# The first attention in one pass: norms by GpSimd powers in pairs of tiles, rings for whole-sequence copies, one tanh of 256 columns, context rows loaded once

## The diff under test

The three blocks become one loop over the tiles, written out without hardware loops. A tile passes through it at fixed lags (scores at step 2, exponential at 5, products with the weights at 6, tanh and blend at 7, addition into `x` at 8).

- The layer norm moves to ScalarE (one Identity with scale and shift, written once, into a ring of 10). Transposed tiles have a ring of 10, scores a ring of 6. The second copy of the normed and of the transposed tile is gone.
- The norms are taken on GpSimd, for two tiles at a time: add, power 0.5, add, power -1, each of 77x2, waiting for one another.
- The gate's weights and bias are halved once, so that one tanh of 256 columns serves both parts.
- The blend is now apart = xn - h and both = xn + h on GpSimd, blend = tanh(gate/2) * apart on VectorE, mix = blend + both on GpSimd, and VectorE adds mix with half the gate factor into `x`.
- The context rows are loaded once, in four transfers among the first loads; the sums of squares of them move to the routing block of the first mixture, behind its exponential.

The diff (what is taken away is cut to "..."; it stands in full above):

```diff
@@ -132,6 +132,9 @@
             for half in range(2):
                 tiles = slice(half * NT // 2, (half + 1) * NT // 2)
                 sp.dma_start(g.x[:, tiles, :], io["x"][:, tiles, :]).then_inc(g.x_in[half], 16)
+            for i in range(NT // 8):
+                sp.dma_start(g.ctx_rows[:, i * 8:(i + 1) * 8, :], io["ctx"][i * 8:(i + 1) * 8].rearrange("n s d -> s n d")
+                             ).then_inc(g.ctx_rows_in[i], 16)
             for name in ("L0a", "L0f"):
                 for dst, src in g.loads[name]:
                     sp.dma_start(dst, src).then_inc(g.weights_in[name], 16)
@@ -253,239 +256,223 @@
 def l0_attention(nc, g, io):
...
+    TURN, SCORE, WEIGH, JOIN, MIX, ADD = 1, 2, 5, 6, 7, 8
+    N2, EPS, SMOOTH = 2 * D, 1e-8, 9.0
+    ROOT, XS, AS, DEN = 4, 10, 6, slice(T, T + 1)
     with ExitStack() as ctx:
...
+        m = Memory(nc, ctx, "a0")
+        xn, xT = m.sb("xn", [P, XS, D]), m.sb("xT", [P, XS, T])
         ctxT = m.sb("ctxT", [P, 4, S])
...
+        tenth, attn = m.sb("tenth", [S, 2, T]), m.sb("attn", [S, AS, T])
+        junk, ex = m.sb("junk", [S, 2, T]), m.sb("ex", [S, 2, T])
+        norm, nine = m.sb("norm", [S, NT]), m.sb("nine", [S, NT])
+        numT, rden = m.sb("numT", [P, 2, T]), m.sb("rden", [P, NT])
+        za, z, h = m.sb("za", [P, 2, N2]), m.sb("z", [P, 2, N2]), m.sb("h", [P, 2, N2])
+        apart, both, blend, mix = (m.sb(k, [P, 2, D]) for k in ("apart", "both", "blend", "mix"))
+        half_gate = m.sb("half_gate", [P, 1])
+        consts, ones = m.sb("consts", [S, 4]), m.sb("ones", [S, 1])
+        pT, pS = m.ps("pT"), m.ps("pS")
+        pN, pA, pB = ([m.ps(f"{k}{i}") for i in range(2)] for k in ("pN", "pA", "pB"))
         ctx_in = [m.sem(f"ctx_in{i}") for i in range(4)]
...
+        (ready, halved, normed, turned, copied, scored, taken, leaked, squared, rooted, exped, weighed, num_copied, inverted,
+         begun, based, joined, summed, tanhed, parted, united, blended, mixed, added) = (m.sem(k) for k in (
+             "ready", "halved", "normed", "turned", "copied", "scored", "taken", "leaked", "squared", "rooted", "exped",
+             "weighed", "num_copied", "inverted", "begun", "based", "joined", "summed", "tanhed", "parted", "united", "blended", "mixed", "added"))
         block = ctx.enter_context(nc.Block())
         @block.sync
         def _(sp):
...
+            for n in range(NT):
+                if n >= 4:
+                    sp.wait_ge(scored, n - 3)
+                sp.dma_start(ctxT[:, n % 4, :], io["ctxT"][n]).then_inc(ctx_in[n % 4], 16)
+        @block.gpsimd
+        def _(pool):
+            pool.memset(consts[:, 0:1], EPS / SMOOTH ** 2).then_inc(ready, 1)
+            pool.memset(consts[:, 1:2], 0.5).then_inc(ready, 1)
+            pool.memset(consts[:, 2:3], EPS / SMOOTH).then_inc(ready, 1)
+            pool.memset(consts[:, 3:4], -1.0).then_inc(ready, 1)
+            pool.memset(ones[:, :], 1.0).then_inc(ready, 1)
+            pool.wait_ge(ready, 5)
+            for t in range(SCORE, NT + MIX):
+                k = t - MIX
+                if 0 <= k < NT:
+                    pool.wait_ge(tanhed, k + 1)
+                    if k >= 2:
+                        pool.wait_ge(blended, k - 1)
+                    pool.tensor_tensor(apart[:, k % 2, :], xn[:, k % XS, :], h[:, k % 2, 0:D], ALU.subtract
+                                       ).then_inc(parted, 1)
+                    if k >= 2:
+                        pool.wait_ge(mixed, k - 1)
+                    pool.tensor_tensor(both[:, k % 2, :], xn[:, k % XS, :], h[:, k % 2, 0:D], ALU.add
+                                       ).then_inc(united, 1)
+                n = t - SCORE - 1
+                if 0 <= n < NT and n % 2:
+                    pair = n // 2
+                    v, r = norm[:, n - 1:n + 1], nine[:, n - 1:n + 1]
+                    pool.wait_ge(squared, n + 1)
+                    pool.tensor_tensor(v, v, consts[:, 0:1].broadcast_to([S, 2]), ALU.add).then_inc(rooted, 1)
+                    pool.wait_ge(rooted, pair * ROOT + 1)
+                    pool.tensor_tensor(v, v, consts[:, 1:2].broadcast_to([S, 2]), ALU.pow).then_inc(rooted, 1)
+                    pool.wait_ge(rooted, pair * ROOT + 2)
+                    pool.tensor_tensor(v, v, consts[:, 2:3].broadcast_to([S, 2]), ALU.add).then_inc(rooted, 1)
+                    pool.wait_ge(rooted, pair * ROOT + 3)
+                    pool.tensor_tensor(r, v, consts[:, 3:4].broadcast_to([S, 2]), ALU.pow).then_inc(rooted, 1)
+                if 0 <= k < NT:
+                    pool.wait_ge(blended, k + 1)
+                    pool.wait_ge(united, k + 1)
+                    if k >= 2:
+                        pool.wait_ge(added, k - 1)
+                    pool.tensor_tensor(mix[:, k % 2, :], blend[:, k % 2, :], both[:, k % 2, :], ALU.add
+                                       ).then_inc(mixed, 1)
+        @block.scalar
+        def _(act):
+            for t in range(NT + MIX):
+                n = t - MIX
+                if 0 <= n < NT:
+                    act.wait_ge(summed, n + 1)
+                    if n >= 2:
+                        act.wait_ge(united, n - 1)
+                        act.wait_ge(blended, n - 1)
+                    act.activation(h[:, n % 2, :], z[:, n % 2, :], ACT.Tanh).then_inc(tanhed, 1)
+                n = t - TURN
+                if 0 <= n < NT:
+                    act.wait_ge(turned, n + 1)
+                    if n >= XS:
+                        act.wait_ge(joined, n - XS + 1)
+                    act.copy(xT[:, n % XS, :], pT[:, 0:T]).then_inc(copied, 1)
+                n = t - WEIGH
+                if 0 <= n < NT:
+                    act.wait_ge(rooted, (n // 2 + 1) * ROOT)
+                    if n >= 2:
+                        act.wait_ge(weighed, n - 1)
+                    act.activation(ex[:, n % 2, :], attn[:, n % AS, :], ACT.Exp, scale=nine[:, n:n + 1]
+                                   ).then_inc(exped, 1)
+                n = t - SCORE
+                if 0 <= n < NT:
+                    act.wait_ge(scored, n + 1)
+                    if n >= 2:
+                        act.wait_ge(leaked, n - 1)
+                    act.mul(tenth[:, n % 2, :], pS[0:S, 0:T], 0.1).then_inc(taken, 1)
+                n = t - SCORE - 1
+                if 0 <= n < NT:
+                    act.wait_ge(leaked, n + 1)
+                    if n >= 2:
+                        act.wait_ge(squared, n - 1)
+                    act.activation(junk[:, n % 2, :], attn[:, n % AS, :], ACT.Square, scale=1.0 / SMOOTH,
+                                   accum_out=norm[:, n:n + 1]).then_inc(squared, 1)
+                n = t
+                if n < NT:
+                    if n >= XS:
+                        act.wait_ge(united, n - XS + 1)
+                    act.activation(xn[:, n % XS, :], g.x[:, n, :], ACT.Identity, scale=g.rstd[:, n:n + 1],
+                                   bias=g.shift[:, n:n + 1]).then_inc(normed, 1)
+                n = t - WEIGH
+                if 0 <= n < NT:
+                    act.wait_ge(weighed, n + 1)
+                    if n >= 2:
+                        act.wait_ge(joined, n - 1)
+                    act.copy(numT[:, n % 2, :], pN[n % 2][:, 0:T]).then_inc(num_copied, 1)
         @block.tensor
         def _(pe):
...
+            pe.wait_ge(ready, 5)
+            for t in range(NT + MIX):
+                n = t - TURN
+                if 0 <= n < NT:
+                    pe.wait_ge(normed, n + 1)
+                    if n >= 1:
+                        pe.wait_ge(copied, n)
+                    pe.transpose(pT[:, 0:T], xn[:, n % XS, :], g.ident[:, :]).then_inc(turned, 1)
+                n = t - SCORE
+                if 0 <= n < NT:
+                    pe.wait_ge(ctx_in[n % 4], n // 4 * 16 + 16)
+                    pe.wait_ge(copied, n + 1)
+                    if n >= 1:
+                        pe.wait_ge(leaked, n)
+                    pe.matmul(pS[0:S, 0:T], ctxT[:, n % 4, :], xT[:, n % XS, :], start=True, stop=True
+                              ).then_inc(scored, 1)
+                n = t - JOIN
+                if 0 <= n < NT:
+                    if n == 0:
+                        pe.wait_ge(g.weights_in["L0a"], 16 * len(g.loads["L0a"]))
+                        pe.wait_ge(halved, 3)
+                    if n >= 2:
+                        pe.wait_ge(based, n - 1)
+                    pe.matmul(pA[n % 2][:, 0:N2], xT[:, n % XS, :], g.w_l0[:, 0, :], start=True, stop=True
+                              ).then_inc(begun, 1)
+                    pe.wait_ge(num_copied, n + 1)
+                    if n >= 2:
+                        pe.wait_ge(summed, n - 1)
+                    pe.matmul(pB[n % 2][:, 0:N2], numT[:, n % 2, :], g.w_l0[:, 1, :], start=True, stop=True
+                              ).then_inc(joined, 1)
+                n = t - WEIGH
+                if 0 <= n < NT:
+                    pe.wait_ge(g.ctx_rows_in[n // 8], 16)
```

(148 more changed lines are left out.)

## What the kernel has to compute

```python
def _L0_xattn_ref(query, context, W_lin, b_lin, W_gate, b_gate, smooth):
    def l2norm(x, axis):
        norm = jnp.sqrt(jnp.sum(x * x, axis=axis, keepdims=True) + EPS) + EPS   # EPS = 1e-08
        return x / norm
    attn = jnp.einsum('bsd,bqd->bsq', context, query)
    attn = jax.nn.leaky_relu(attn, negative_slope=0.1)
    attn = l2norm(attn, axis=2)
    a = jax.nn.softmax(jnp.swapaxes(attn, 1, 2) * smooth, axis=2)
    weighted_ctx = jnp.einsum('bqs,bsd->bqd', a, context)
    cat = jnp.concatenate([query, weighted_ctx], axis=2)
    h = jnp.tanh(cat @ W_lin + b_lin)
    g = jax.nn.sigmoid(cat @ W_gate + b_gate)
    return query * g + h * (1.0 - g)

x = x + jnp.tanh(g_xattn[0]) * _L0_xattn_ref(_layernorm(x), ctx_1024, ..., 9)
x = x + jnp.tanh(g_ffn[0]) * _L0_ffn_ref(_layernorm(x), ...)
... # six more parts, each on _layernorm(x)
```

## The kernel as it stood

| what | value |
|---|---|
| time, median of 3 (lowest to highest) | 1650.9 us (1649.86 to 1653.83) |
| time of the profiled execution | 1658.52 us |
| its span in the trace | 1656.7 us |
| granted TensorE clock, mean | 0.854 of full |
| busy, share of the span: TensorE / VectorE / ScalarE / GpSimd | 79% / 56% / 42% / 35% |

### Its profile

One profiled execution on the slowest core, in us unless ns is written; L12 is line 12 of the kernel. 1 busy time (PEld: TensorE's weight loads), 2 busy tenths in 40 slices (PEclk: granted clock), 3 DMA queues, 4 the chain that ended last, 5 costly groups with the idle time before them and its releaser, 6 DMA issues. The chain is left out here.

```text
span 1656.7 us, 44366 instructions
## 1 busy us (share of the span) xinstructions
PE 1309.7 (79%) x15172; PEld 1026.7 (62%) x15172; DVE 930.6 (56%) x2887; ACT 700.9 (42%) x1976; POOL 578.6 (35%) x788
## 2 busy tenths in 40 slices
PE   4676867999982699489997399998499999863664
PEld 2554755777761599478785177776277777662342
DVE  6596993455457433347765655555455555467321
ACT  4663533555521534134452455554144444334321
POOL 0001422111106655156530433330765553000586
PEclk9998986999975699858995589999599999955798
DMA  3102100000010488311101144552111000130132
GB/s 94 24 17 87 46 1 10 10 7 6 4 40 13 123 245 233 93 41 45 42 23 51 38 134 145 145 143 78 36 28 25 23 21 10 61 119 4 29 43 34
DMA packets 106213, 98.27 MB, mean 59 GB/s; under 512 B 35726, under 2 KB 81614, under 8 KB 105292
## 3 DMA queue, kind: packets, MB, share of 16 engines
q1 hardware_dynamic: 91788, 74.21, 15.4%
q0 software_dynamic: 14272, 22.04, 6.6%
HBM read 75.01 MB, written 19.92 MB: 57 GB/s over the span
## 5 line engine op out<-in xcount | busy, mean ns | idle before, releaser
L962 DVE TENSOR_REDUCE a_nmax<-a_pS 128x8 f32<-128x616 f32 x128 | 102.2, 798 | 129.5 <-PE a_pS L806 122.9
L929 ACT ACTIVATE a_exT<-a_pST 77x2048 f32<-77x2048 f32 x64 | 119.9, 1873 | 60.8 <-PE a_pST L835 60.8
L983 DVE RECIPROCAL a_over<-a_pO 128x128 f32<-128x128 f32 x64 | 61.3, 958 | 97.1 <-PE a_pO L849 39.0
L830 PE MATMUL a_pST<-a_qT,a_kS 32*77 32x128 f32 x2048 | 109.1, 281 | 0.0
L791 POOL TENSOR_TENSOR a_kS<-a_kT,a_quad 128x308 f32<-128x308 f32 x64 | 44.8, 700 | 180.4 <-ACT a_xT L915 167.9
L2174 POOL DMA_INDIRECT m2e_xg<-rows,m_index x71 | 67.1, 945 | 115.1 <-PE m2e_pX L2211 109.3
L806 PE MATMUL a_pS<-a_kS,a_qT 32*128 32x308 f32 x512 | 100.4, 468 | 6.3 <-POOL a_kS L791 3.7
L835 PE MATMUL a_pST<-a_nT,a_pick_s 32*77 32x128 f32 x2048 | 104.4, 273 | 0.0
L2280 DVE SCALAR_TENSOR_TENSOR m2e_tanh_h<-m2e_tanh_h,m2e_pU 128x512 f32<-128x512 f32 x71 | 48.8, 687 | 84.9 <-ACT m2e_first L2259 84.9
L2224 PE MATMUL m2e_pU<-m2e_xT,m2e_w_up 128*128 128x128 f32 x568 | 85.6, 296 | 0.0
L2257 ACT ACTIVATE m2e_tanh_h<-m2e_pU,m_parity 128x512 f32<-128x512 f32 x71 | 48.8, 687 | 83.2 <-PE m2e_pU L2224 83.2
(11 more groups left out here) (524 smaller groups left out, 3644.3 us busy)
## 6 DMA issues: line engine op xcount, KB each, us to landing
m1e_w_up<-in_up SPq DMA_DIRECT2D x71, 256.0 KB
m2e_w_up<-in_up SPq DMA_DIRECT2D x71, 256.0 KB
results<-m1e_y SPq DMA_DIRECT2D x71, 64.0 KB
results<-m2e_y SPq DMA_DIRECT2D x71, 64.0 KB
a_ctxT<-in_ctxT SPq DMA_DIRECT2D x64, 38.5 KB, 1.8
g_x<-in_x SPq DMA_DIRECT2D x2, 1024.0 KB, 6.8
g_down_swiglu<-in_down SPq DMA_DIRECT2D x2, 1024.0 KB, 7.7
g_down<-in_down SPq DMA_DIRECT2D x1, 2048.0 KB, 10.1
```

Of the source, the lines that this page charges most:

```text
L830: pe.matmul(pST[0:S, q, j * T:(j + 1) * T], group(kS, q)[:, d.v, j, :], group(qT, q)[:, d.v, :], start=True, stop=False)
L929: act.activation(exT[:, d.two, :].rearrange("s (q x) -> s q x", q=G), pST[0:S, :, :], ACT.Exp, scale=float(W) ** -0.5).then_inc(exped, 1)
L962: return dve.tensor_reduce(to, pS[:, :, 0:J * S].rearrange("p q (j s) -> p q j s", s=S), AX.X, ALU.max, negate=True).then_inc(maxed, 1)
L983: dve.reciprocal(over[:, :], pO[:, TOTAL]).then_inc(divided, 1)
```

## Measured

Change in run time: -1.1%.

The changed kernel takes 1632.7 us (median of 4, 1627.4 to 1640.9) against 1651.3 us before, a ratio of 0.989 with a 95% interval of 0.984 to 0.994.

What follows compares the result with a forecast made beforehand. GpSimd was to limit the first attention's joined loop: 32 steps of 2.8 us (90 us) plus about 12 us filling and draining, 102 us instead of 125, a gain of 23; kernel 1629 us, range 1612 to 1643.

Steps and rivals of the forecast that it cites:

- The stage's length: First attention: predicted at 102 us instead of 125, a gain of 23 us.
- 2.8 us per tile: Joined loop of the first attention: 2.6 to 3.0 us per tile, 2.8 in the middle.
- GpSimd's chain of norms: Joined loop: two additions and two powers per pair of tiles, with waits 1.8 to 2.6 us per pair.
- the price of a power of two columns: Norms on GpSimd: a two-column power put between 0.57 and 0.96 us, from 0.574 for one column.
- filling and draining: Ends of the joined loop: eight steps, about 12 us.
- the 90 of 32 times 2.8: Middle of the joined loop: 32 steps of 2.8 us, 90 us.
- GpSimd as the limit: Joined loop: GpSimd becomes the limit; its last addition follows chain and blend, and VectorE's next step waits for it.
- its terms for GpSimd: Joined loop, per tile: three 128-column additions, 1.37 us, and the norms with waits, 0.9 to 1.3 us.
- The other engines: Joined loop, work per tile: VectorE and ScalarE about 1.9 us each, TensorE a little over 2 us.
- the squares of the context rows: Routing block: sums of squares on ScalarE behind the exponential lie beside VectorE's chain and cost nothing.
- The context rows loaded at the beginning: Kernel's start: 1.3 MB loaded earlier may delay it by a few us, taken as 1.
- The way in which the kernel might have become slower: First attention: a two-column power costs 2 us, stage about 140 us, kernel 1666 us; slower given chance 0.03.

## Afterwards

### Why the prediction came out right, and what in its reasoning did not

**The main cause.** The kernel is 18.6 us faster (1632.7 against 1651.3 us), and its first attention is 21.3 us shorter (104.0 against 125.3 us), because work and waits were taken out of both loops, and not because two loops became one. With the loop cut in two again, all norms taken at once between the loops as before and the layer norm on VectorE once per tile, the first attention took 99.3 us, less than the 104.0 of the single loop; the whole kernel took as long, 1632.3 us. With those two loops and the blend's sums back on VectorE as well, it took 107.9: this alone is 17.4 of the 21.3 us. Of the 8.6 us between these two, 5.4 are the sums that GpSimd takes; the other 3.3 lie in the score loop, the same program at a granted clock of 0.90 and of 0.65. With the sums on VectorE the second copies, the second layer norm, the second tanh, the per-tile context loads with their squares, a dummy instruction of VectorE's and the hardware loops were gone, and the second loop's pipeline was one step shorter. The traces place 7.9 of the 17.4 us in the score part; 5.6 in the beginning of the mix part, where the first exponential no longer stands behind a transfer and a square (2.2) and the way from it to the first addition into `x` is shorter (3.4); and 3.7 in the 31 tiles behind, where VectorE works without a break and lost the dummy instruction (2.14 us per tile against 2.26) and the border of the hardware loop at every fourth tile (0.32), and gave some of that back in its first tiles. The second tanh gave nothing in the mix part: ScalarE had sat idle 26 us there before its tanh.

**What the single loop pays and costs.** With the two powers per pair of tiles replaced by products, so that the norms are left out, the single loop took 90.5 us, 8.8 less than the two loops: overlapping scores and blend does help. But the single loop takes its norms pair by pair while it runs, and the powers that it uses for them cost 13.5 us. The two together make the single loop 4.7 us longer than two loops. That ScalarE and TensorE set its pace instead is ruled out by the same run, since none of their work was removed.

**The stage's length.** The prediction put it at 102 us, and the kernel at 1629; they were 104.0 and 1632.7. It took 2.8 us per tile with GpSimd's chain of norms at 1.8 to 2.6 us per pair. Measured were 5.70 us per pair, 2.85 per tile, and a chain of 2.1. It had read the price of a power of two columns as between 0.57 and 0.96 us, from a row of one column (0.574); it was 0.76 and 0.69. The estimate of 12 us for filling and draining was short: the first addition into `x` came 17.1 us after the beginning, and 0.9 us followed the last. The 31 further tiles took 86.0 us rather than the 90 of 32 times 2.8, since the last ones have no chain. That the sum came within 2 us is in part luck: it was 6 us short at the ends and 4 us long between them.

**GpSimd as the limit.** The prediction said that GpSimd, idle in this stage before, becomes the limit, and that its last addition, behind the norm chain and VectorE's blend, holds up VectorE's next step. That is how the trace runs. The size was looser: its terms for GpSimd add up to 2.3 to 2.7 us per tile, and it went to 2.6 to 3.0 without a row for the difference. Of 5.70 us per pair GpSimd spends 4.7 on its sums and its chain; it waits twice for half a microsecond, for VectorE's blend and for ScalarE's tanh. The pace is set by a loop through three engines, of which the norm chain is the longest link, since it stands in GpSimd's queue ahead of the mix that VectorE needs. With products for powers that chain was 1.00 us shorter per pair, and the pair 0.90.

**The other engines.** The prediction put VectorE at about 1.9 us per tile; it was busy 63.4 / 32 = 1.98. TensorE, put at a little over 2, was busy 2.33. ScalarE, put at 1.9 too, was busy 2.07: the layer norm takes 0.484 us there, against 0.342 on VectorE before. The Trainium skill, page "ScalarE: Activation LUTs", section "What ACT_TABLE_LOAD costs", says that each per-partition pointer operand adds about 93 ns to an activation; the traces agree roughly, with 0.484 for two pointers, 0.400 for the exponential with one (77x128), and 0.292 for a square with none (77x128), steps of 84 and 108 ns.

**What was said to cost nothing.** The prediction counted nothing for the squares of the context rows. Moved behind the exponential of the first mixture's routing, they run from 485.2 to 494.5 us; that block and the index after it take 55.3 us up to the same instruction, as before, while ScalarE's work there grew from 8.0 to 17.3 us. The context rows loaded at the beginning were allowed 1 us; the stage began at 20.9 instead of 21.0 us, so they cost none. The way in which the kernel might have become slower, a power of two columns at several times the price of one, did not happen; a second column adds 0.14 to 0.21 us to 0.55, and this is what the pairs live on. With the chain run for every tile the stage took 115.5 us and the kernel 1648.1, against 1650.2 for the kernel before on the same chip: a ratio of 0.997, which is no clear difference.

**What stays open.** The division of the 17.4 us is read from the traces; no run took the second copies, the second layer norm, the context loads, the pipeline's step and the hardware loops apart, and none joined the loops without the savings. That the place of the chain in GpSimd's queue matters, and not only its length, is read from the waits; no run put the mix ahead of it. The 4.7 us between one loop and two come from one trace of each, and the kernel in two loops also has two PSUM buffers each for transposes and scores, where the single loop has one. The 8 us that the profiled execution gained outside the first attention go with a higher granted clock in a later attention (0.85 against 0.82), and why the clock differed there was not looked into.

### What to carry to other kernels

When a change joins two loops and also takes work out of them, ask which of the two pays: here the same savings in two loops gave 99.3 us for the stage against 104.0 in one. Look, too, at what stands ahead of a loop's first useful instruction: with the savings in two loops, 5.6 us of the 17.4 lay ahead of the first addition into `x`. Before moving a serial chain to an otherwise idle engine, look at what stands behind it in that engine's queue; two powers of 0.76 and 0.69 us held up a sum that two other engines were waiting for, and cost 13.5 us. Where such an instruction has a large fixed price (here a power took 0.55 us for one column and 0.69 to 0.76 for two), run it for several tiles at once.

### What the runs showed of the hardware

Two of VectorE's instructions on two SBUF operands, a product and an addition, take longer while GpSimd works on SBUF operands beside them. In two loops, with the blend on GpSimd, VectorE's product starts just after GpSimd's sum, tile after tile:

```profile
79.13 0.45 POOL L390 TENSOR_TENSOR a0b_both<-a_xn,a0b_h 128x128 f32<-128x128 f32 x1
79.20 0.53 DVE L469 TENSOR_TENSOR a0b_blend<-a0b_h,a0b_apart 128x128 f32<-128x128 f32 x1
...
81.06 0.45 POOL L390 TENSOR_TENSOR a0b_both<-a_xn,a0b_h 128x128 f32<-128x128 f32 x1
81.13 0.53 DVE L469 TENSOR_TENSOR a0b_blend<-a0b_h,a0b_apart 128x128 f32<-128x128 f32 x1
```

With the sums on VectorE and GpSimd idle the same product takes 0.28:

```profile
90.83 0.28 DVE L460 TENSOR_TENSOR a0b_blend<-a0b_h,a0b_apart 128x128 f32<-128x128 f32 x1
...
92.97 0.28 DVE L460 TENSOR_TENSOR a0b_blend<-a0b_h,a0b_apart 128x128 f32<-128x128 f32 x1
```

0.25 us per tile are 8 us in 32 tiles, one reason why three sums taken from VectorE (0.20 us each between starts, 19 us in 32 tiles) shortened the mix loop by only 5.4 us; another is that VectorE sat idle 4.6 us in all before this product, which needs GpSimd's first sum. In the changed kernel the addition into `x` shows the same, 0.53 us beside GpSimd's apart and 0.34 without. The Trainium skill, page "SBUF — State Buffer", section "SBUF: two separate sides", says that a VectorE instruction with two SBUF inputs and a GpSimd instruction that reads SBUF take a shared port pair in turn, each for a whole instruction. The traces agree in part: the product starts 0.07 us after GpSimd's sum and ends 0.15 us after it (79.58 and 79.73), so it is lengthened by 0.25 us, and not by the 0.38 us that the sum still had to run.
